# Order of the small steps in both passes of a gated feed-forward beside attention

### Which function is being tuned?

```python
x = x + 0.5 * ffn0(ln(x))     # first feed-forward
x = x + attn0(ln(x))          # causal attention, 16 heads of 8
x = x + 0.5 * ffn0(ln(x))     # second feed-forward, same weights
x = x + 0.5 * ffn1(ln(x))     # 8 experts of 512, one per token, 256 rows each
x = x + rglru(ln(x))          # gated linear recurrence
x = x + 0.5 * ffn1(ln(x))

def ffn0(h):                  # 16 experts of 64 columns, 4 per token, and one shared of 128
    s = sigmoid(h @ gate_w.T)                    # router
    cw = 2.5 * (s kept at the 4 best of the 2 best groups of 4) / their sum
    act = silu(h @ Wg) * (h @ Wu)                # for all 16 experts
    return h + (act * cw) @ Wd + (silu(h @ Ws_g) * (h @ Ws_u)) @ Ws_d
```

### What does the change do?

In the first feed-forward VectorE takes `mul` of a chunk right behind the steps T, Q and K of that step number, ahead of all other small steps. The second batch's S and A there move to the first batch's steps before the chunks. In the second feed-forward, S and A of batches 1 and 2 move into the last steps of attention, those of batch 3 to steps 10 and 11. R1, m1, C and m2 of the expert router of batches 0 and 1 come one step later, and m3 of batches 0, 1 and 2 stands first in its step; the dispatches come one step later. The four splits of the expert weights `w1` move from steps 15 to 25 to steps 26 to 30. TensorE runs 12 filler matmuls instead of 8 before the first transpose, and 5 new ones before the first router.

```diff
--- before.py
+++ after.py
@@ -234,15 +234,16 @@
                 put(key, i + n, name, st, b)
 
 
-        L0_SECOND = [(3, "S"), (4, "A"), (6, "T"), (8, "R"), (8, "r0"), (9, "r1"), (9, "r2"), (10, "r3"), (11, "r4"),
+        L0_SECOND = [(6, "T"), (8, "R"), (8, "r0"), (9, "r1"), (9, "r2"), (10, "r3"), (11, "r4"),
                      (13, "W")]
         L0_LATER = [(-4, "S"), (-3, "A"), (1, "T"), (3, "R"), (4, "r0"), (5, "r1"), (5, "r2"), (6, "r3"), (6, "r4"),
                     (8, "W")]
-        L1_LATER = [(-4, "S"), (-3, "A"), (2, "T"), (4, "R"), (5, "r0"), (5, "r1"), (6, "r2"), (6, "r3"), (7, "r4"),
+        L1_LATER = [(2, "T"), (4, "R"), (5, "r0"), (5, "r1"), (6, "r2"), (6, "r3"), (7, "r4"),
                     (8, "W")]
         L1_FRONT = [(0, "S"), (2, "A"), (3, "T"), (4, "R1"), (5, "m1"), (6, "C"), (7, "m2"), (7, "m3")]
         front("pre", 0, ST_F0, 0, [(0, "S"), (2, "A"), (3, "T"), (5, "R"),
                                    (6, "r0"), (7, "r1"), (8, "r2"), (9, "r3"), (10, "r4")])
+        front("pre", 0, ST_F0, 1, [(6, "S"), (10, "A")])
         put("f0", 6, "W", ST_F0, 0)
         front("f0", 0, ST_F0, 1, L0_SECOND)
         for b in range(2, B):
@@ -284,11 +285,17 @@
 
         for b in range(1, B):
             front("f1", NK * (b - 1), ST_F1, b, L1_LATER if b > 1 else
-                  [(0, "S"), (1, "A"), (2, "T"), (4, "R"), (5, "r0"), (6, "r1"), (6, "r2"), (7, "r3"), (7, "r4"), (9, "W")])
+                  [(2, "T"), (4, "R"), (5, "r0"), (6, "r1"), (6, "r2"), (7, "r3"), (7, "r4"), (9, "W")])
+        for b, (key, i) in ((1, ("at", NU)), (2, ("at", NU + 8)), (3, ("f1", NK + 1))):
+            put(key, i, "S", ST_F1, b)
+            put(key, i + (1 if key == "f1" else 3), "A", ST_F1, b)
         for b in range(B - 1):
-            front("f1", NK * b + 12, ST_M0, b, [(0, "S"), (1, "A"), (3, "T"), (4, "R1"), (5, "m1"), (6, "C"), (6, "m2"), (7, "m3")])
+            later = b < B - 2
+            front("f1", NK * b + 12, ST_M0, b, [(0, "S"), (1, "A"), (3, "T"), (4 + later, "R1"), (5 + later, "m1"), (6 + later, "C"),
+                                                (6 + later, "m2")])
+            side.setdefault(("f1", NK * b + 19 + later), []).insert(0, ("m3", ST_M0, b))
             for j in range(TB):
-                put(*(("f1", NK * b + 21 + j) if b < B - 2 else ("m0", 1)), "D", ST_M0, TB * b + j)
+                put(*(("f1", NK * b + 22 + j) if b < B - 2 else ("m0", 1)), "D", ST_M0, TB * b + j)
         front("m0", 0, ST_M0, B - 1, L1_FRONT)
         for j in range(TB):
             put("m0", 7, "D", ST_M0, NT - TB + j)
@@ -750,8 +757,8 @@
                         zero(i)
                     if key == "f0" and i == 9:
                         split_hi(pjh[:, :], stage[:, 0:PJ_N], in_w, 16)
-                    if key == "f1" and i in (15, 18, 21, 24):
-                        c = slice(1024 * (i // 3 - 5), 1024 * (i // 3 - 4))
+                    if key == "f1" and 26 <= i < 30:
+                        c = slice(1024 * (i - 26), 1024 * (i - 25))
                         split_hi(w1h[:, c], stage[:, c], in_w1, 16)
                     if key in ("f0", "f1"):
                         if i < NF:
@@ -919,9 +926,11 @@
                                     tile_max[g % 2][:, :, :, :].rearrange("p t k h -> p h t k"), X, ALU.max,
                                     negate=True).then_inc(mx_done, 1)
 
-            def besides(key, i):
+            def besides(key, i, urgent=None):
                 for name, st, n in beside(key, i, "dve"):
                     op = (name, st, n)
+                    if urgent is not None and urgent != (name in ("T", "Q", "K")):
+                        continue
                     if name == "S":
                         if st == ST_F0 and n == 1:
                             v.wait_ge(in_xr, 16)
@@ -1132,7 +1141,13 @@
                 for i in range(count):
                     if key == "at" and i < NU:
                         max_unit(i)
-                    besides(key, i)
+                    if key == "f0":
+                        besides(key, i, True)
+                        if 4 <= i < NF:
+                            mul(0, i)
+                        besides(key, i, False)
+                    else:
+                        besides(key, i)
                     if key == "f0" and i == NK:
                         half_in(ST_F0, 0)
                         v.wait_ge(krow_zero, 2)
@@ -1142,13 +1157,13 @@
                         magnitude()
                     if key == "f0" and i == 11:
                         split_lo(pjl[:, :], stage[:, 0:PJ_N], pjh[:, :], 4)
-                    if key == "f1" and i in (16, 19, 22, 25):
-                        n = i // 3 - 5
+                    if key == "f1" and 27 <= i < 31:
+                        n = i - 27
                         c = slice(1024 * n, 1024 * n + 1024)
                         split_lo(w1l[:, c], stage[:, c], w1h[:, c], 5 + n)
                     if key in ("f0", "f1"):
-                        if i < NF and (key == "f1" or i >= 4):
-                            mul(int(key[1]), i)
+                        if i < NF and key == "f1":
+                            mul(1, i)
                         for n in downs_at(int(key[1]), i):
                             if n % NK == NK - 1:
                                 settle()
@@ -1415,7 +1430,7 @@
                     ins = pe.transpose(bank(("YT", st, b))[:, P * j:P * j + P], rr[:, c:c + P], ident)
                 ins.then_inc(misc, 1)
 
-            LEAD = {("T", ST_F0, 0): 8, ("T", ST_M0, B - 1): 16, ("R1", ST_M0, B - 1): 5, ("C", ST_M0, B - 1): 4,
+            LEAD = {("T", ST_F0, 0): 12, ("R", ST_F0, 0): 5, ("T", ST_M0, B - 1): 16, ("R1", ST_M0, B - 1): 5, ("C", ST_M0, B - 1): 4,
                     ("XT", 0, 0): 48, ("T", ST_RG, 0): 56, ("T", ST_RG, 1): 8, ("XT", 1, 0): 34}
 
             def idle_work(op):
```

### Where does the old version spend its time?

One profiled execution on the slowest core, in us unless ns is written; L12 is line 12 of the kernel. 1 busy time (PEld: TensorE's weight loads), 2 busy tenths in 40 slices (PEclk: granted clock), 3 DMA queues, 4 the chain that ended last, 5 costly groups with the idle time before them and its releaser, 6 DMA issues.

```text
span 608.3 us, 9485 instructions
## 1 busy us (share of the span) xinstructions
PE 511.9 (84%) x3219; PEld 381.8 (63%) x3219; DVE 414.9 (68%) x1224; ACT 266.3 (44%) x461; POOL 215.5 (35%) x235
## 2 busy tenths in 40 slices
PE   4878698997999997999989887969888995556893
PEld 3668596885555554655647776858746963444692
DVE  4697839529787787597726786977655827984571
ACT  4765132313766664567584252514312306930230
POOL 2070624440222222122233433544640542146054
PEclk9979999998999999799999997979999999755997
DMA  6040537632525224113516040504012120111210
GB/s 201 29 139 4 176 129 178 186 112 74 164 99 161 80 80 156 54 56 104 160 25 288 27 132 12 157 10 145 32 45 77 37 85 15 36 46 47 77 33 27
DMA packets 42207, 56.16 MB, mean 92 GB/s; under 512 B 5842, under 2 KB 22768, under 8 KB 41904
## 3 DMA queue, kind: packets, MB, share of 16 engines
q1 hardware_dynamic: 40112, 51.73, 27.2%
q0 software_dynamic: 2048, 3.83, 1.9%
HBM read 40.77 MB, written 15.07 MB: 92 GB/s over the span
## 4 chain that ended last, share of the span: by engine, by line
PE 48%; DVE 25%; issue 11%; ACT 6%; POOL 5%; DMA 4%; POOLq 0%; SPq 0%; DVEq 0%
PE ps L1312 6%; PE ps L1166 6%; PE ps L1281 6%; DVE xn L809 6%; PE ps L1168 5%; PE ps L1167 5%; PE ps L1297 5%; PE ps L1241 5%; PE ps L1397 2%; DVE tile_max L913 2%; PE ps L1284 2%; DVE stats L795 2%; DVE xl L824 2%; PE ps L1184 2%; POOL disp L555 1%
## 5 line engine op out<-in xcount | busy, mean ns | idle before, releaser
L913 DVE TENSOR_REDUCE tile_max<-ps 128x4 f32<-128x512 f32 x160 | 101.3, 682 | 26.8 <-PE ps L1281 13.9
L634 ACT ACTIVATE sil<-ps 128x512 f32<-128x512 f32 x72 | 42.9, 598 | 107.9 <-PE ps L1168 107.8
L1166 PE MATMUL ps<-xh,wuh 128*128 128x512 f32 x144 | 65.6, 455 | 15.7 <-DVE pair L900 10.0
L651 ACT ACTIVATE arena_f<-ps 128x512 f32<-128x512 f32 x112 | 61.7, 599 | 30.9 <-PE ps L1297 30.4
L1297 PE MATMUL ps<-arena_r,krow 128*128 128x512 f32 x160 | 69.9, 449 | 0.8 <-issue 0.4
L1281 PE MATMUL ps<-arena_r,qrow 128*128 128x512 f32 x160 | 67.1, 431 | 3.2 <-DVE tile_max L913 2.2
L529 POOL TENSOR_TENSOR xs<-veps,mhalf 128x4 f32<-128x4 f32 x24 | 25.2, 1051 | 112.8 <-DVE veps L802 112.8
L1168 PE MATMUL ps<-xl,wuh 128*128 128x512 f32 x144 | 59.8, 415 | 0.0
L1167 PE MATMUL ps<-xh,wul 128*128 128x512 f32 x144 | 59.8, 415 | 0.0
L547 POOL TENSOR_SCALAR_AFFINE_SELECT arena_f<-arena_f 128x512 f32<-128x512 f32 x32 | 20.3, 635 | 101.7 <-ACT arena_f L651 101.7
L809 DVE TENSOR_SCALAR xn<-xs 128x128 f32<-128x128 f32 x96 | 47.6, 575 | 6.9 <-POOL xs L529 6.9
(11 more groups left out here) (202 smaller groups left out, 1205.2 us busy)
## 6 DMA issues: line engine op xcount, KB each, us to landing
xf<-cw_rows SPq DMA_DIRECT2D x44, 256.0 KB, 3.7
cwb_own<-cw_rows SPq DMA_DIRECT2D x20, 256.0 KB, 3.7
arena_f<-in_w SPq DMA_DIRECT2D x2, 2048.0 KB, 10.2
qrow<-q_rows SPq DMA_DIRECT2D x16, 192.0 KB
arena_r<-k_rows SPq DMA_DIRECT2D x64, 48.0 KB
krow<-k_rows SPq DMA_DIRECT2D x16, 192.0 KB
arena_r<-q_rows SPq DMA_DIRECT2D x64, 48.0 KB
disp<-empty SPq DMA_DIRECT2D x2, 1056.0 KB, 8.4
```

The lines of the kernel that those rows point to most:

```text
L634: sc.activation(sil[:, n % 2, :], GU[n % 2][:, 0, :], ACT.Silu).then_inc(silu_done, 1)
L651: sc.activation(pt[k][:, :, P * (t - k):P * (t - k) + P], src, ACT.Exp, scale=DH ** -0.5).then_inc(exp_done, 1)
L913: v.tensor_reduce(tile_max[g % 2][:, t, k, :], src, X, ALU.max).then_inc(max_done, 1)
L1166: pe.matmul(dst, ah, bh, start=start, stop=False)
```

### How fast was the old version?

| | |
|---|---|
| time, median of 3 | 612.37 us (611.24 to 614.84) |
| the profiled execution | 610.15 us, span 608.3 us |
| TensorE (PE) busy | 511.9 us, 84% of the span |
| VectorE (DVE) busy | 414.9 us, 68% |
| ScalarE (ACT) busy | 266.3 us, 44% |
| GpSimd (POOL) busy | 215.5 us, 35% |
| mean granted clock of TensorE | 0.932 |
| first feed-forward | to about 135 us |
| attention | about 136 to 318 us |
| second feed-forward | about 318 to 452 us |

### What happened to the run time?

Faster: a run takes 1.3% less time than it did.

The changed kernel takes 604.5 us (median of 6, 601.49 to 607.06) against 612.4 us before: ratio 0.9865, 95% interval 0.9835 to 0.9895. That is 7.9 us faster; forecast were 597 us in a range of 587 to 606 us. The profiled execution of the changed kernel took 601.49 us, with a span of 599.8 us.

A forecast was written before the change was run, and what follows sets the result against it. TensorE was taken to set the pace, except for late VectorE handovers and the clock tails after them. Each feed-forward's terms made 13 us; 60% of 26 us, 16 us, off 612.4 gave 597 us, 587 to 606 in 8 of 10 cases.

The forecast's parts named there:

- 26 us: Both feed-forwards: 13 us each from stops, lower clock and earlier starts; 60% expected to be kept, 16 us.
- stops of 5.85 and 4.13 us: Second feed-forward: TensorE's waits for the expert norm's low half; removing them counted as 4.5 + 3.5 us, plus 3 us clock.
- the early second norm: Second feed-forward: the second batch's norm, moved into attention's drain, was to give 2 us.
- Together 13 us: First feed-forward: 2.5 + 3.5 + 2.5 us of stops, about 1 us smaller waits, 2 us clock tails, 1.5 us fillers.
- The second batch's early norm: First feed-forward: norm put ahead of the first product, against TensorE's 2.64 us wait; counted 2.5 us.
- the products put first: First feed-forward: products ahead of everything but the low halves, against TensorE's 4.05 us wait for a product; counted 3.5 us.
- The fillers before the router: First feed-forward's start: extra filler products before the first router should start the chunks at full clock; 1.5 us net.
- The stop of 2.84 us: First feed-forward: TensorE's wait for another product, to go once products come first; counted 2.5 us.
- the old 4.96 us normalisation: First feed-forward, VectorE: claimed as the one cause of TensorE's 4.05 us wait, the product sitting behind it; counted 3.5 us.
- attention and the last two stages stay as they are: Attention and the last two stages: no change in time expected.
- the prediction's premise: Where the change acts: after a gap TensorE's clock falls to the lower level for some microseconds, so a gap costs a tail.
- The prediction's way to end slower: Both feed-forwards: late weights and crowded splits make two new 5.85 us stops in each; about 620 us, slower 0.05.

### Why the gain came, and why it was half of the forecast

The forecast was faster, 612.4 to 597 us (16 us, kept of 26 us that were counted at stops, clock and start, half in each feed-forward); measured were 604.5 us, ratio 0.9865 (0.9835 to 0.9895), inside the range of 587 to 606 us, with half the gain.

**The main cause of the gain is the second feed-forward's order of small steps, and in it the norms taken out of its chunks, without which nothing is left.** With these norms alone put back, the kernel took 614.1 us, ratio 0.9999 (0.9964 to 1.0033). In the traces the second feed-forward took 116.2 us before, 108.5 us after, and 120.4 us with the norms back (first matmul of its first chunk to that of its last). The norms are needed, but they did not remove the stops of 5.85 and 4.13 us: those stayed away with the norms back. The later expert router, dispatches and weight splits removed them. With the norms back, stops of 1.70 and 3.79 us, and of 2.62 and 1.89 us, for products and router weights stood in their place. Whether the norms alone would gain anything was not tried.

**Why only half came** has three measured parts: in the first feed-forward 6.4 of 10.1 us of lead went again, attention ate 2.9 us more, and the second feed-forward gave 7.6 us in the trace of the changed kernel but only 4.1 to 5.7 us in three others with the same order.

**Second feed-forward: right on the stops, at the upper end in size.** Its stops of 5.85 and 4.13 us, for the low half of the expert norm, were counted with the clock behind them and the early second norm as 13 us, of which 60%, 8 us, should stay. Both vanished; the lead rose by 6.3 us over the first, by 6.3 us over chunks 24 and 25 with the second, and by 3.2 us through the early second norm, where 2 us were counted. TensorE's lead stood at 14.0 us at chunk 25, from 0.75 us at chunk 0. New stops between, behind chunk 25 and in the chunks with the four weight splits took it back to 8.4 us, so the gain is 7.6 us in this trace. That this meets the 8 us is in part luck. Three other profiled kernels with this order in the second feed-forward took 110.4, 111.8 and 112.1 us there instead of 108.5 us, against 116.2 to 116.6 us in three with the old order. And with the second feed-forward's part alone the kernel took 608.2 us, ratio 0.9931 (0.9898 to 0.9964), a gain of 2 to 6 us.

**First feed-forward: right on the stops it removes, wrong on what remains.** The step that failed is "Together 13 us" for this stage, of which 60%, 8 us, should stay: 3.7 us stayed in the trace, and with this part alone the whole gained 1.9 us in the medians (ratio 0.9972, 0.9943 to 1.0001). The second batch's early norm and the products put first did give 2.8 and 4.2 us at their places, the latter with 1.2 us more by the next chunk, and the lead was 10.1 us at chunk 9. The fillers before the router, with the start, gave 0.6 us instead of 1.5 us, which is within the scatter of starts: TensorE began the chunks 1 to 2 us sooner and then waited 1.07 and 1.19 us for products that now had the early statistics and a slow small step ahead of them. The stop of 2.84 us, counted at 2.5 us, gave nothing: stops of 2.67 us for a weighted product and 1.47 us for router weights stand in its place, and the lead went from 4.6 to 3.9 us there. After chunk 9 the lead lost 1.2 us in a stop of 1.29 us for a product, 3.6 us in the stop of 5.23 us, and 1.4 us more by the next chunk, whose first matmuls ran at the lower clock (one every 0.43 us). It rose again to 6.9 us at chunk 26 and lost 3.3 us at a stop of 3.00 us for a weighted product.

What the prediction missed behind the 5.23 us is a collision. It read the old 4.96 us normalisation as a thing in the product's way, so that changing the order would free the product. But these four instructions take 0.28 us each in the changed kernel, and had taken 1.24 us each while GpSimd was working off weightings back to back. The order put another group of small steps into the same burst, the eight router steps, six of them at 1.2 us, and the next product waited behind those. With GpSimd's weighting of the first batch cut to 8 of 512 columns, the eight steps took 1.4 us instead of 8.2 us, the 5.23 us stop was gone, the first feed-forward ended 6.9 us earlier (5.7 us, if the earlier start of its first chunk is taken off), and the kernel took 596.6 us, ratio 0.9728 (0.9666 to 0.9790).

The Trainium skill, in SBUF — State Buffer, "Who interferes with whom", has this as a rule: a VectorE instruction with two inputs in SBUF, or one in a 2-port mode, contends with a GpSimd instruction that reads SBUF, and "Whoever issues first gets the shared pair for the whole instruction". By that rule each small step waits for one weighting, and the trace agrees: 1.17 to 1.31 us for six of the eight steps against 1.25 us a weighting, while a product, with one input in PSUM, takes 0.69 us inside the same burst.

**Attention: wrong.** The prediction's "attention and the last two stages stay as they are" failed for attention: it took 184.8 us instead of 181.9 us, and ate 2.9 of the 3.7 us. It was 184.7 to 185.8 us in the three profiled kernels that have the new first feed-forward and leave the weighting and attention's own norm as they are, and 181.9 and 182.1 us in the two with the old first feed-forward. The work need not differ: 185.8 us is the kernel with the first feed-forward's part alone, whose attention is the code of the kernel before. A stop of 2.35 us for a norm is followed by a granted clock of 0.54 in the next 6 us (0.53 to 0.56 in these kernels), where it stays at 1.00 when the stage starts 3.7 us later. The lead fell by 2.5 us there and by 1.4 us more around a second stop of 1.36 us. So the prediction's premise, that after a gap the clock falls, holds for some gaps only: the same gap cost a tail in one kernel and none in the other. With that norm two steps earlier, the changed kernel's attention took 180.0 us at a clock of 1.00; the same edit in the kernel before took only 0.5 us off attention. So the first feed-forward's part alone moved the whole by little (610.8 us).

**The rival that came in part.** The prediction's way to end slower was two new stops of the size of the 5.85 us one in each feed-forward, from late router weights and crowded splits. Late weights did make stops of 2.67 and 3.00 us for weighted products, and 3.4 us of lead went over chunks 30 to 33, with the last splits on VectorE; one stop, 5.23 us for the router steps in the burst, came near the old size. That was too little to end slower.

Left open: why the clock falls behind the same stop in one kernel and not in the other, and how much of the 3.4 us the late splits cost by themselves; neither was tried. The kernel with the norm two steps earlier showed once more that the place of a clock fall counts: its attention gained 4.8 us in the trace, and its second feed-forward, unchanged, lost 3.3 us. There the clock fell, to 0.50 over 5 us, only after TensorE had stood 1.89 us for router weights; in the changed kernel it fell before that wait, which shrank to 0.39 us. By the whole times the earlier norm is worth 0.4% in the changed kernel and in the kernel before alike, so the traces alone speak for its special worth in the changed kernel.

### What carries over to other kernels?

Before a late instruction is reordered, compare its duration with that of the same instruction elsewhere in the trace: here steps of 1.2 us that take 0.2 us elsewhere were held up by another engine, and so were the steps that were put in their place; move the steps out of the burst, or the burst away. Follow a gain as a lead, chunk by chunk, into the stages that the edit does not touch: here 10.1 us became 3.7 and then 0.75 us before the next gain came. Profile more than one kernel with the same stage before its gain is believed: here one order gave 4.1 to 7.6 us. When a part is put back, look at which stops return, and not at the time alone. Small stops of TensorE may be worth removing even in a stage that seems settled, since its clock can fall behind one when an earlier stage gets shorter.

### What did the runs show of the hardware?

- VectorE's small steps with both inputs in SBUF took 1.17 to 1.31 us each beside back-to-back GpSimd instructions of 1.25 us, and 0.17 to 0.22 us beside GpSimd instructions of 0.2 us with gaps; a product of 128x512 with one input in PSUM took 0.69 us in both.
- The same 2.35 us stop of TensorE, in the same work, was followed by the lower of its two levels (granted clock 0.53 to 0.56 over 6 us, so mostly 1.2 GHz) when it ended at 231.2 to 231.5 us (and at 224.2 us, in the kernel with the weighting cut short), and by full clock (1.00, 2.4 GHz) when it ended at 235.5 and 235.9 us. A 512-wide matmul of these streams starts every 0.43 us at the lower level and every 0.23 us at the upper.
- The spread of the changed kernel's executions, 601.5 to 607.1 us, goes with the clock: mean granted clocks of 0.933 and 0.934 at 601.5 and 603.5 us, 0.917 to 0.922 at 605.5 to 607.1 us, with one execution between (0.923 at 603.0 us).
